# Layer 3 experts: the output stored without them, and their results added to it by accumulating scatters

### Which function is being tuned?

```python
# x: (4, 256, 128); 8 experts, 128 -> 512 -> 128; capacity 1024 / 8 = 128 tokens each
residual = x.reshape(S, M)
attn_out = layer_norm(residual, attn_nw, attn_nb)
gates = softmax(attn_out @ wg)
idx = argmax(gates)                       # one expert for each token
mask1 = one_hot(idx)
locations = cumsum(mask1, axis=0) - mask1 # place of a token in its expert
mask1 = mask1 * (locations < capacity)    # tokens beyond 128 are left out
# dispatched[e, place] = attn_out of that token
h = gelu(dispatched[e] @ inter_w[e] + inter_b[e])
expert_out = h @ output_w[e] + output_b[e]
moe_out = expert_out at the token's place * its gate
res_mlp_out = gelu(attn_out @ res_inter_w + res_inter_b) @ res_output_w + res_output_b
coef = softmax(attn_out @ res_coef)       # two weights for each token
out = res_mlp_out * coef[:, :1] + moe_out * coef[:, 1:] + residual
```

### Which lines change?

The residual branch is finished without the experts and stored into `out` in four transfers of one batch each. The weight of a token travels with its row through the table (column `D` of `labelled_rows`). VectorE multiplies each expert's result and its bias by that weight, and GpSimd adds the product into `out` with a scatter that accumulates (`compute_op=ALU.add`), once all four stores are `written`. `slot_returns3`, its blanking and its reload are gone.

The choice of slots is made for all eight tiles at once, from a comparison with the largest logit, where lines L2558 to L2608 worked by halves with a sort and an index search; the count of places is one sequence of products behind the first product of the residual branch, and all eight table scatters wait for one signal. The turning and copying of the experts' rows goes by pairs of experts and not by fours. Four of the tiles' first normalisations move behind the second ones. In the diff, the bodies of the removed functions `compare`, `choose` and `place` are left out (they stand above).

```diff
-            sp.dma_start(net.back3.rearrange("(p n) d -> p n d", p=P), net.blank[:, 0:D].unsqueeze(1).to_broadcast([P, T, D])).then_inc(net.table_ready, 16)
...
-    def pe_places(pe, j):
...
-        view = lambda a: net.ps[:, PLACES[j], a * NE3:end * NE3].rearrange("p (t e) -> p t e", e=NE3)
-        nc.tensor.matmul(view(first), before, mask[:, first:end, :], start=True, stop=False)
...
-            a = max(t + 1, first)
-            last = nc.tensor.matmul(view(a), net.ones[:], mask[:, t, :].unsqueeze(1).to_broadcast([P, end - a, NE3]),
-                                    start=False, stop=t == end - 2)
+    def pe_places(pe):
+
+        pe.wait_ge(mask_ready, 1)
+        view = lambda a: net.ps[:, PLACES, a * NE3:T * NE3].rearrange("p (t e) -> p t e", e=NE3)
+        nc.tensor.matmul(view(0), before, mask[:], start=True, stop=False)
+        for t in range(T - 1):
+            last = nc.tensor.matmul(view(t + 1), net.ones[:], mask[:, t, :].unsqueeze(1).to_broadcast([P, T - 1 - t, NE3]),
+                                    start=False, stop=t == T - 2)
         last.then_inc(places_ready, 1)
...
-            sp.wait_ge(returned, 16 * NE3)
             for j in range(HALF):
-                sp.dma_start(back[:, half_tiles(j), :], net.back3.rearrange("(t p) d -> p t d", p=P)[:, half_tiles(j), :]).then_inc(back_loaded[j], 16)
-            for t in range(T):
-                sp.wait_ge(final, t + 1)
-                sp.dma_start(out[t // NT, (t % NT) * P:(t % NT + 1) * P, :], net.x_all[:, t, :]).then_inc(written, 16)
-            sp.wait_ge(written, 16 * T)
+                sp.wait_ge(based, HT * (j + 1))
+                for b in range(B * j // HALF, B * (j + 1) // HALF):
+                    sp.dma_start(out[b].rearrange("(t p) d -> p t d", p=P), net.x_all[:, b * NT:(b + 1) * NT, :]).then_inc(written, 16)
+            sp.wait_ge(written, 16 * B)
...
-            residual_in(pe, 0, range(4))
-            pe_places(pe, 0)
-            residual_in(pe, 1, (0, 1))
...
-            residual_in(pe, 1, (2, 3))
+            residual_in(pe, 0, (0,))
+            pe_places(pe)
+            residual_in(pe, 0, (1, 2, 3))
+            residual_in(pe, 1, range(4))
...
-            for j in range(HALF):
...
+            def turn_sent(j):
+
+                for e in (2 * j, 2 * j + 1):
                     pe.wait_ge(row_loaded[e], 16)
-                    last = nc.tensor.transpose(net.ps[:, j, (e % HT) * CAP:(e % HT + 1) * CAP], rows_in[:, e, 0:D], net.ident[:])
+                    last = nc.tensor.transpose(net.ps[:, j % 2, (e % 2) * CAP:(e % 2 + 1) * CAP], rows_in[:, e, 0:D], net.ident[:])
                 last.then_inc(sent_turned, 1)
+            turn_sent(0)
+            turn_sent(1)
...
-                    if e % HT == 0:
-                        pe.wait_ge(sent_copied, e // HT + 1)
+                    if e % 2 == 0:
+                        pe.wait_ge(sent_copied, e // 2 + 1)
...
+                    if e in (1, 3):
+                        turn_sent((e + 3) // 2)
...
-            for j in range(HALF):
-                act.wait_ge(exp_in, j + 1)
-                nc.scalar.activation(e10[:, half_tiles(j), :], e10[:, half_tiles(j), :], ACT.Exp).then_inc(exp_out, 1)
+            act.wait_ge(exp_in, 1)
+            nc.scalar.activation(e10[:], e10[:], ACT.Exp).then_inc(exp_out, 1)
...
+
+            def copy_sent(j):
                 act.wait_ge(sent_turned, j + 1)
-                nc.scalar.activation(at["sent"][:, j * BANK:(j + 1) * BANK], net.ps[:, j, :], ACT.Identity, scale=net.col("L3_nw", 0),
-                                     bias=net.col("L3_nb", 0)).then_inc(sent_copied, 1)
...
+                                     scale=net.col("L3_nw", 0), bias=net.col("L3_nb", 0)).then_inc(sent_copied, 1)
+            copy_sent(0)
+            copy_sent(1)
+            for e in range(NE3):
...
+                if e in (1, 3):
+                    copy_sent((e + 3) // 2)
...
-            pool.wait_ge(net.table_ready, 64)
+            pool.wait_ge(net.table_ready, 48)
...
-                pool.wait_ge(slots_ready, t // HT + 1)
+                pool.wait_ge(slots_ready, 1)
...
+            pool.wait_ge(written, 16 * B)
             for e in range(NE3):
...
-                nc.gpsimd.indirect_dma_start(out=net.back3, out_offset=bass.IndirectOffsetOnAxis(ap=rows_in[:, e, D + 1:D + 2].bitcast(U32), axis=0),
-                                             in_=eo[:, e, :], in_offset=None, bounds_check=T * P - 1, oob_is_err=False).then_inc(returned, 16)
-            pool.wait_ge(returned, 16 * NE3)
+                nc.gpsimd.indirect_dma_start(out=out.rearrange("b s d -> (b s) d"),
+                                             out_offset=bass.IndirectOffsetOnAxis(ap=rows_in[:, e, D + 1:D + 2].bitcast(U32), axis=0),
+                                             in_=eo[:, e, :], in_offset=None, bounds_check=T * P - 1, oob_is_err=False,
+                                             compute_op=ALU.add).then_inc(added, 16)
+            pool.wait_ge(added, 16 * NE3)
 
         @block.vector
...
             dve_normed_var(nc, link, net, T, 1e-12, var_ready, AGAIN)
...
+            dve_normalise(nc, net, rows_of(z_rows), rows_of(x), HT)
+
+            dve.wait_ge(logits_ready, HALF)
+            for es, m, _ in kinds:
+                last = nc.vector.reduce_max(m, logits[:, :, es], AX.X)
+            link(last)
+            for es, m, _ in kinds:
+                last = nc.vector.tensor_tensor(e10[:, :, es], logits[:, :, es], spread(m, es.stop - es.start), ALU.subtract)
+            last.then_inc(exp_in, 1)
+            link(nc.vector.tensor_tensor(eq, logits[:, :, 0:NE3], spread(mx[:, 0:T], NE3), ALU.is_equal))
+            upto = net.iota[:, 0:NE3].unsqueeze(1).to_broadcast([P, T, NE3])
+            link(nc.vector.scalar_tensor_tensor(eq, eq, float(NE3), upto, ALU.mult, ALU.subtract))
+            link(nc.vector.reduce_max(first, eq, AX.X))
+            nc.vector.tensor_tensor(mask[:], eq, spread(first, NE3), ALU.is_equal).then_inc(mask_ready, 1)
+
+            dve.wait_ge(exp_out, 1)
+            for es, _, s in kinds:
+                last = nc.vector.reduce_sum(s, e10[:, :, es], AX.X)
+            link(last)
+            link(nc.vector.reciprocal(sm[:], sm[:]))
+            link(nc.vector.tensor_tensor(e10[:, :, NE3:NE3 + 2], e10[:, :, NE3:NE3 + 2], spread(sm[:, T:2 * T], 2), ALU.mult))
+            nc.vector.tensor_tensor(labelled_rows[:, :, D], e10[:, :, NE3 + 1], sm[:, 0:T], ALU.mult)
+
+            dve.wait_ge(mask_ready, 1)
+            dve.wait_ge(places_ready, 1)
+            loc, slot = mx[:, 0:T], mx[:, T:2 * T]
+            link(nc.vector.tensor_tensor(place_rows[:], net.ps[:, PLACES, 0:T * NE3].rearrange("p (t e) -> p t e", t=T), mask[:], ALU.mult))
+            link(nc.vector.reduce_sum(loc, place_rows[:], AX.X))
+            link(nc.vector.scalar_tensor_tensor(slot, first, -float(CAP), loc, ALU.mult, ALU.add))
+            nc.vector.tensor_scalar(loc, loc, float(CAP), None, ALU.is_lt)
+            link(nc.vector.tensor_scalar(slot, slot, float(NE3 * CAP) - OUTSIDE, None, ALU.add))
+            link(nc.vector.tensor_tensor(slot, slot, loc, ALU.mult))
+            nc.vector.tensor_scalar(slots, slot, OUTSIDE, None, ALU.add).then_inc(slots_ready, 1)
...
-            dve.wait_ge(rows_ready, HALF)
...
-            def compare(j):
...
-            def choose(j):
...
-            def place(j):
...
-            compare(0)
-            compare(1)
-            choose(0)
-            choose(1)
-            place(0)
-            place(1)
...
-            link(nc.vector.reciprocal(sm[:, T:2 * T], sm[:, T:2 * T]))
-            link(nc.vector.tensor_tensor(e10[:, :, NE3:NE3 + 2], e10[:, :, NE3:NE3 + 2], spread(sm[:, T:2 * T], 2), ALU.mult))
-            link(nc.vector.tensor_tensor(r["p8"][:, :, 0], top[:, :, 0], e10[:, :, 9], ALU.mult))
...
-            for t in range(T):
-                last = nc.vector.scalar_tensor_tensor(x[:, t, :], z_rows[:, t, :], e10[:, t, 8:9], x[:, t, :], ALU.mult, ALU.add)
-            link(last)
+                for t in range(4 * j, 4 * j + 4):
+                    nc.vector.scalar_tensor_tensor(x[:, t, :], z_rows[:, t, :], e10[:, t, NE3:NE3 + 1], x[:, t, :], ALU.mult, ALU.add).then_inc(based, 1)
+
+            def weigh_bias(e):
+                dve.wait_ge(row_loaded[e], 16)
+                link(nc.vector.tensor_scalar(biases[:, e, :], net.row("L3_ob", e), rows_in[:, e, D:D + 1], None, ALU.mult))
+            weigh_bias(0)
             for e in range(NE3):
+                if e + 1 < NE3:
+                    weigh_bias(e + 1)
                 dve.wait_ge(expert_ready, e + 1)
-                nc.vector.tensor_tensor(eo[:, e, :], net.ps[:, 4 + e % 2, 0:D], net.row("L3_ob", e), ALU.add).then_inc(expert_copied, 1)
-            for t in range(T):
-                dve.wait_ge(back_loaded[t // HT], 16)
```

(84 more changed lines are left out.)

### What does the profiler show before the change?

One profiled execution on the slowest core, in us unless ns is written; L12 is line 12 of the kernel. 1 busy time (PEld: TensorE's weight loads), 2 busy tenths in 40 slices (PEclk: granted clock), 3 DMA queues, 4 the chain that ended last, 5 costly groups with the idle time before them and its releaser, 6 DMA issues. The chain is left out here.

```text
span 1006.4 us, 20413 instructions
## 1 busy us (share of the span) xinstructions
PE 885.1 (88%) x6457; PEld 669.1 (66%) x6457; DVE 644.1 (64%) x2597; ACT 578.4 (57%) x1606; POOL 343.3 (34%) x509
## 2 busy tenths in 40 slices
PE   6999997777887888999999999999879977988884
PEld 4777774544655556677777777777759955576664
DVE  5565557657766767566577676667554686867631
ACT  5877775654777766765666565566444413362322
POOL 1344336653556552123333343342424600000033
PEclk9999998998999998999999999999998998889997
DMA  9990000000000000000000016000027550000011
GB/s 301 140 241 24 1 2 1 1 22 1 1 1 1 2 2 1 1 2 25 1 2 2 2 42 241 1 12 2 12 64 228 159 200 1 0 1 3 1 32 52
DMA packets 41678, 46.02 MB, mean 46 GB/s; under 512 B 4346, under 2 KB 35167, under 8 KB 40806
## 3 DMA queue, kind: packets, MB, share of 16 engines
q1 hardware_dynamic: 39430, 40.54, 15.0%
q0 software_dynamic: 2144, 4.19, 1.4%
HBM read 34.65 MB, written 10.83 MB: 45 GB/s over the span
## 5 line engine op out<-in xcount | busy, mean ns | idle before, releaser
L321 POOL TENSOR_SCALAR arena<-arena,recip 128x256 f32<-128x256 f32 (+3 forms) x384 | 200.5, 534 | 413.3 <-DVE recip L284 412.6
L256 ACT ACTIVATE arena<-arena,negmax 128x256 f32<-128x256 f32 (+3 forms) x384 | 208.4, 544 | 74.0 <-DVE negmax L301 73.2
L213 PE MATMUL ps<-ident,arena 128*128 128x128 f32 x960 | 152.6, 281 | 16.0 <-DVE arena L276 12.4
L213 PEld LDWEIGHTS ps<-ident,arena 128*128 128x128 f32 x960 | 113.3, 143 | 67.7 <-issue 52.7
L301 DVE CUSTOM_DVE_ANT_0 arena<-ps,kmask_all 128x512 f32<-128x512 f32 x128 | 87.4, 690 | 76.5 <-PE ps L201 74.8
L201 PE MATMUL ps<-arena 64*128 64x256 f32 (+2 forms) x768 | 99.5, 378 | 4.3 <-DVE negmax L301 3.6
L225 PE MATMUL ps<-arena 128*64 128x128 f32 (+1 forms) x1280 | 98.9, 293 | 0.0
L225 PEld LDWEIGHTS ps<-arena 128*64 128x64 f32 x1280 | 70.6, 137 | 31.4 <-issue 25.5
L276 DVE COPY arena<-ps 128x512 f32<-128x512 f32 (+1 forms) x128 | 83.4, 652 | 2.8 <-PE ps L213 2.6
L301 DVE CUSTOM_DVE_ANT_0 arena<-ps,mask 128x256 f32<-128x256 f32 x128 | 48.7, 421 | 50.3 <-PE ps L201 28.9
L201 PEld LDWEIGHTS ps<-arena 64*128 64x128 f32 x768 | 61.3, 188 | 25.0 <-issue 16.3
(11 more groups left out here) (400 smaller groups left out, 1766.8 us busy)
## 6 DMA issues: line engine op xcount, KB each, us to landing
arena<-in_fc SPq DMA_DIRECT2D x23, 256.0 KB, 2.9
slot_table<-blank SPq DMA_DIRECT2D x1, 4716.0 KB, 36.7
experts<-in_fc SPq DMA_DIRECT2D x1, 2304.0 KB, 11.4
experts<-in_proj SPq DMA_DIRECT2D x1, 2304.0 KB, 17.0
experts<-in_inter SPq DMA_DIRECT2D x1, 2048.0 KB, 9.7
experts<-in_output SPq DMA_DIRECT2D x1, 2048.0 KB, 14.1
arena<-in_L_ffn_wqkv SPq DMA_DIRECT2D x2, 768.0 KB
arena<-slot_returns SPq DMA_DIRECT2D x6, 256.0 KB, 3.1
```

The costliest lines, as they stand in the source:

```text
L213: last = nc.tensor.transpose(net.ps[:, self.turn_bank + u % 2, dst:dst + P], net.probs[:, u % 4, src:src + P], net.ident[:])
L256: nc.scalar.activation(x, x, ACT.Exp, bias=net.negmax[:, u % 4, i:i + 1], scale=-1.0, accum_out=net.sums[:, u % 4, i:i + 1]).then_inc(self ...
L321: nc.gpsimd.tensor_scalar(x, x, net.recip[:, u % 4, i:i + 1], 1.0, ALU.mult, ALU.mult).then_inc(self.normed, 1)
```

### How fast was the old version?

| | |
|---|---|
| median of 3 runs | 1005.46 us (1004.01 to 1009.22) |
| the profiled execution | 1008.21 us, span 1006.4 us |
| PE, busy share of the span | 88% |
| DVE, busy share | 64% |
| ACT, busy share | 57% |
| POOL, busy share | 34% |
| granted TensorE clock, mean | 0.954 |

### What was predicted before the run?

The last 65 us were taken as a serial chain, its end bound by GpSimd and transfers. The terms summed as 1005.5 - 8.3 - 2.5 + 1.0 = 995.7; the forecast was 995.5 us, range 991.5 to 1001.0.

### What happened to the run time?

New time over old: 0.9917, so faster.

The changed kernel takes 998.81 us (median of 5 runs, 995.55 to 1000.05), the kernel before 1005.46 us (median of 5 runs, 1003.73 to 1009.22). The ratio is 0.9917, with a 95% interval of 0.9889 to 0.9945: about 8 us faster; the medians lie 6.65 us apart.

What follows compares the result with a forecast made beforehand.

Steps and rivals of the forecast that it cites:

- The reload, the weighting and the store leave the end: Behind the last scatter's landing: the 9.1 us of reload, weighting on VectorE and store go, counted as minus 8.3 us.
- About 0.8 us of closing stays: At the kernel's end: about 0.8 us of closing remains of the 9.1 us tail.
- 1 us for the adding: At the last scatter's landing: 1 us more allowed, since an adding scatter also reads its destination.
- The last scatter starts 2.5 us sooner: Ahead of the end: earlier slots, pairs and a partly closed hole together give minus 2.5 us.
- slots that come about 1 us earlier: VectorE's choice of slots loses its halves and index search; all slots are there about 1 us earlier.
- pairs of experts worth another 1 to 1.5 us: Before the experts: pairs replace four rows' transposes and a copy of 512 columns, 1 to 1.5 us sooner.
- part of a hole: In GpSimd's row of result scatters: part of a hole of about 1.3 us before the fifth closes.
- The other side, an adding scatter at over twice the price: GpSimd or queue: adding scatters cost over twice 1.8 us, eight take some 28 us, end near 1010; 0.06 for slower.
- 8.3 less 1.0: At the end: minus 8.3 us for the removed tail, plus 1.0 us allowed for the adding scatter's last landing.

### Why was the prediction right, and where a term was off?

The forecast was 995.5 us with a range of 991.5 to 1001.0, and 0.88 for faster; 998.81 us lies in it, and the kernel is faster. All positions below are read within the stage, which runs from the statistics that open the experts of layer 3 to the end of the kernel: 65.5 us before, 57.0 after.

The main cause of the outcome, with a little more than half of the gain, is the shorter end: with the output stored ahead of the experts' results and these added to it, the time from the start of the last scatter to the end of the kernel fell from 11.31 to 6.00 us, 5.3 of the 8.5 us that the stage lost. The other 3.2 us come from an earlier start of that scatter. With the old end put back and all else as changed, the end took 11.39 us again, the stage 61.6 us and the kernel 1001.44 us (1005.23 before): 4.6 us of the gain hang on the new end, since its slower scatters eat 0.8 us ahead of it, and 3.9 us remain for the new choice of slots and the pairs. With the new end alone in the kernel before, the stage took 62.6 us and the kernel 1002.9: only 2.9 us, because the place that the weights of the tokens had there, a longer table scatter, the clock's fall and the adding scatters cost 2.6 us ahead of the end.

Point by point:

- **The reload, the weighting and the store leave the end: right.** They took 9.1 us behind the landing of the last result, and nothing of that stands behind the last scatter now. The store of the residual part had landed at 973.2, and the first expert result was ready at 973.74, so that GpSimd's wait for the store held nothing, with 0.5 us to spare.
- **About 0.8 us of closing stays: wrong, it was 2.7 us.** This is the mis-sized term. The last scatter landed at 991.0 and the kernel ended at 993.7. Before, SyncE's store was the last to land, and GpSimd's drain of 1.36 us was hidden some 8 us ahead of the end. Now GpSimd itself waits for the last landing and drains for 1.37 us behind it. With that wait moved to SyncE's queue the end took 5.04 us instead of 6.0: about 1 us is the place of the wait. Of the 1.7 us that remained there from the landing to the end, 1.2 were spent before too (1005.2 to 1006.4); the forecast had counted them too low. The other 0.5 goes with the drain, which ended some 0.6 us behind the landing there.
- **1 us for the adding: nearly right for the last landing, too low in all.** With plain scatters into the output (which overwrite the residual part) the end took 4.86 us, 1.14 less. What was not foreseen is GpSimd's share: an adding scatter holds it for 1.55 us and not 0.98, the eight start 1.85 us apart, and the results come every 1.79 us. So the last scatter starts 0.73 us later than plain ones would.
- **The last scatter starts 2.5 us sooner: it was 3.2, in part by another way.** The forecast had slots that come about 1 us earlier, and pairs of experts worth another 1 to 1.5 us and part of a hole. The rows were loaded 1.0 us sooner (28.81 instead of 29.84 us behind the statistics; no run parts the new choice of slots from the later normalisations), but TensorE did not come to them sooner: behind the longer dense branch it began to turn them at 31.94 us, before at 31.73. It then waited for no row, and turned four experts' rows ahead of the first products, which waited for the copy of two:

```profile
968.63 0.60 PE L2464 MATMUL ps<-ident,arena 128*128 128x128 f32 x4
969.76 2.02 PE L2477 MATMUL ps<-arena,experts 128*128 128x128 f32 x16 [0.53 <-ACT arena L2510]
```

Before, it turned all eight there, waiting for rows four times (eight turnings up to 976.34; 972.61 is 31.73 us behind the statistics):

```profile
972.61 0.30 PE L2465 MATMUL ps<-ident,arena 128*128 128x128 f32 x1 [2.83 <-DMA arena<-slot_table]
...
976.13 3.00 PE L2476 MATMUL ps<-arena,experts 128*128 128x128 f32 x16
```

The forecast had these products wait for the turning of four and a copy of 512 columns. That copy was done at 975.06 (974.28 + 0.78), and the products began at 976.13, behind the turning of the eighth.

The turning by pairs brought 2.0 us: with fours put back the last scatter started at 53.05 instead of 51.01 us, with a hole of 1.23 us before the fourth. The forecast had placed that hole before the fifth; it lies before the fourth, and it closed wholly.

- **The other side, an adding scatter at over twice the price: it did not come.** The eight took 13.06 us from first to last start, 13.41 before.

Together 8.3 less 1.0, that is 7.3 us, were forecast for the end, and 5.3 measured; 2.5 for the start, and 3.2 measured. The sum of 9.8 us was 1.3 too large by the stage; that it came so near is in part luck, since the term of the end was too large by 2.0 us and that of the start too small by 0.7. The rest between 995.5 and the median of 998.81 is not in the stage. No run shows where it lies; five runs of the changed kernel spread over 4.5 us, and the start of the stage moved between 932.90 and 941.62 over the eight profiles.

One thing helped that the forecast did not see. While TensorE is at work in this stage, its clock falls to 1.2 GHz once in each of the three orders of its work that were looked at for it. Before, TensorE waited 2.83 us for the loaded rows and then, in short pieces, for more of them; the clock fell there, and the first sixteen expert products took 3.00 us. The windows of the kernel before (us, busy us of PE, PEld, DVE, ACT, POOL, then the granted clock, where 0.50 is 1.2 GHz, the DMA share and GB/s):

```profile
973.00:974.00 1.00, 0.74 (x3) 0.36 (x3) 0.00 (x0) 0.00 (x0) 0.00 (x0) 1.00 0.56 143
...
975.00:976.00 1.00, 0.92 (x3) 0.51 (x4) 0.00 (x0) 0.06 (x1) 0.00 (x0) 0.50 0.26 70
```

In the changed kernel it falls at about 950.2, ahead of most of the dense branch, whose later end (at 968.79) leaves no such wait, and the same products take 2.02 us at the full clock. When a second product ahead of the count of places kept the clock up in front, the wait for the rows was back with 2.19 us, the products took 3.75 us, and the stage was 1.2 us longer.

### What carries over to other kernels?

A result that is only added to something finished earlier need not come back to the core: store the finished part under the work and add the rest with an accumulating scatter; here that was worth 5.3 us at the end, with 1.1 us for the adding paid in it, and 4.6 us in all, because GpSimd's slower scatters took 0.7 us more ahead of it. When a change makes another engine the last one, read that engine's closing instructions too, which were hidden before: GpSimd's drain cost 1.37 us here, and 1.0 of it went when another queue did the waiting. And before a gap of TensorE is closed, look at where the next one opens: the clock's fall moved from the dense branch to the experts, and cost more there.

### What did the hardware show that was not expected?

- **An adding scatter is cut finer.** In the last 20 us of the changed kernel eight scatters made 1152 packets, 144 each; with plain scatters eight made 256, 32 each, of the same 0.24 MB. The rows of GpSimd's queue in the DMA view (packets, MB, share of the engines' time), first of the changed kernel from 974 us on, then of the one with plain scatters from 976 us on:

```profile
q0 software_dynamic: 1152, 0.24, 15.4%
```

```profile
q0 software_dynamic: 256, 0.24, 3.6%
```

An adding scatter holds GpSimd for 1.55 us and not 0.98, and lands after 3.2 us and not 2.1. The Trainium skill (Perfetto Trace Analysis, DMA Instruction — SWDGE (GPSIMD)) says that such an instruction's row ends when GpSimd has written the descriptors, not when the data has moved. The trace agrees: the last scatter's row ends at 989.25, and its landing was seen at 991.0. The Trainium skill (DMA: Bandwidth & Descriptors, Rules for kernel authors) also says that an accumulating transfer reads its destination and writes it later, so that the earlier transfer's signal must be waited for; no run here left that wait out, and it cost nothing (store landed 973.2, first result 973.74).

- **GpSimd's drain is not a fixed cost.** Begun 0.2 us behind the landing it took 1.37 us; begun at 988.5, with the last scatters still to be written and landed, it took 4.93 us and ended about 0.6 us behind the landing.
- **The clock fell behind short gaps.** In the changed kernel TensorE had waited 0.43 us and then 0.68 us, with the logits and one product of the dense branch between, before its granted clock went from 1.00 to 0.50 at about 950.2; with the second gap filled by another product it did not fall there.
